# Four graph layers in one kernel: s_j through memory instead of products, another steady order, written-out ends

### What is the reference?

```python
def _L3(X, A, Wv, bv, aw, ab, Wk, bk):
    Xw = X @ Wv + bv
    sj = Xw @ aw[:d, 0]
    si = Xw @ aw[d:, 0]
    e = leaky_relu(sj[:, None, :] + si[:, :, None] + ab[0], 0.2)
    alpha_matrix = A * exp(e)
    transition = alpha_matrix / (sum(alpha_matrix, -1, keepdims=True) + 1e-12)
    H, Xk = 0, X
    for k in range(3):
        H = H + Xk @ Wk[k] + bk[k]
        Xk = einsum('bij,bjd->bid', transition, Xk)
    return relu(H)
x = layernorm(x + L0(x, adj)); x = layernorm(x + L1(x, adj))
x = layernorm(x + L2(x, mask, adj)); x = layernorm(x + L3(x, adj))
```

### Which lines change?

The products `ksj` go. SyncE sends the s_j columns of `ks` to a row of 256 numbers in memory (`ksjw`), waits for that, and reads the row back into all partitions of `sj_bc` (`ksj`); ScalarE's `kz` reads `sj_bc`. The products get other banks. Every engine's loop has another order of the same steps, and the iterations before and behind the loop are replaced by written-out sequences of their own for each engine. The splitting of the weights is cut into pieces (`hiK`, `loK`, ...) that stand in those sequences, some of the low parts now on GpSimd; two pairs of narrow weight products are merged. The numbers given to a step count pairs (from 0 on SyncE, from 1 on the other engines).

```diff
+        sj_bc, sj_row = sb("sj_bc", G, N), nc.dram_tensor("sj_row", [G, N], F32, kind="Internal").ap()
...
+            def do_ksjw(p):
+                sp.wait_ge(S["ks"], p + 1)
+                gate()
+                sp.dma_start(sj_row.rearrange("g n -> n g"), ks[:, :, 1], allow_slow_non_contiguous=True).then_inc(S["ksjw"], 16)
+            def do_ksj(p):
+                sp.wait_ge(S["ksjw"], 16 * (p + 1))
+                gate()
+                sp.dma_start(sj_bc[:].rearrange("p g n -> p (g n)"), sj_row.rearrange("g n -> (g n)").unsqueeze(0).broadcast_to([128, G * N])).then_inc(S["ksj"], 16)
...
+            with sp.Fori(8, pairs) as t:
+                do_Lx0T(t); do_LadjT1(t - 2); do_LadjT0(t); do_Lx0(t - 1); do_ksjw(t - 6); do_ksj(t - 6); do_Ladj3(t - 5)
+                do_Sy(t - 7); do_Lmask(t - 2); do_Ladj2(t - 2)
...
-                if on("ksj"):
-                    pe.wait_ge(S["ks"], n("ksj"))
-                    for g in range(G):
-                        mm = pe.matmul(bank_of("ksj")[:, g * N:(g + 1) * N], ks[:, g, 1:2].broadcast_to([128, 128]), ident[:], start=True, stop=True)
-                    mm.then_inc(S["ksj"], 1)
...
+            pRow(); pA(); pe.wait_ge(S["weights_lo"], WEIGHT["loM"]); pe.wait_ge(S["mXlo"], 1); do_mW1(1)
+            pe.wait_ge(S["weights_lo"], WEIGHT["loM"]); do_mW0(1); pe.wait_ge(S["mAlo"], 1); do_mA1(1); pe.wait_ge(S["mL0"], 1)
...
+            with pe.Fori(6, pairs) as t:
+                do_S1(t - 2); pe.wait_ge(S["aVlo"], t - 1); pe.wait_ge(S["eT10"], t - 3); do_S0(t - 2); pe.wait_ge(S["ks"], t - 4)
+                pe.wait_ge(S["kylo0"], t - 4); do_PV1(t - 3); pe.wait_ge(S["kylo1"], t - 4); do_PV0(t - 3)
+                pe.wait_ge(S["x11"], t - 2); do_aPV1(t - 1); do_aPV0(t - 1); do_mW0(t + 1); pe.wait_ge(S["x10"], t - 2)
+                do_v1(t - 2); do_out1(t - 3); do_out0(t - 3); pe.wait_ge(S["x00"], t - 2); do_y011(t - 4); do_aXT(t); do_kT(t - 4)
+                do_y010(t - 4); do_mW1(t + 1); do_Ty1(t - 4); do_Ty0(t - 4); do_v0(t - 2); do_aG(t); do_TT1(t - 4); do_TT0(t - 4)
+                do_mA0(t + 1); do_mA1(t + 1); pe.wait_ge(S["aXf"], t); do_x2T(t - 1); pe.wait_ge(S["ev0"], t - 2); do_T01(t - 2)
+                do_aS(t); pe.wait_ge(S["kH1"], t - 4); do_aV(t); do_q1(t - 1); do_k0(t - 1); do_kXT(t - 3); do_q0(t - 1)
+                pe.wait_ge(S["eq1"], t - 1); do_k1(t - 1); do_y20(t - 3); pe.wait_ge(S["ek0"], t - 1); do_y21(t - 3)
+                do_T11(t - 2); do_T10(t - 2); pe.wait_ge(S["eT01"], t - 2); do_T00(t - 2)
...
+                for g in range(G):
+                    act.activation(kl[:, g], sj_bc[:, g], ACT.Exp, bias=ks[:, g, 0:1])
+                    last = act.activation(kl5[:, g], sj_bc[:, g], ACT.Exp, bias=ks5[:, g:g + 1], scale=SLOPE)
```

More of the change, by code:

```diff
@@ L28 @@
 SLOPE = 0.2
[L31 to L58, removed]
-}
@@ L86 @@
-M00 T00 x01 E01 M01 T01 eT01 PV0 ohi0 olo0 out0 S1 x10 E10 M10 T10 eT10 x11 E11 T11 eT11 PV1 ohi1 olo1 hH1 hH2 hRs hN kXT kXhi
-kXlo ks y20 kylo0 Ty0 k1hi0 k1lo0 y21 kyhi1 kylo1 Ty1 k1hi1 k1lo1 TT1 ksj kz kE kW kNm kT kThi kTlo kH1 kH2 kRs yN""".split()
+BANK = {
[3 rows of a table added]
+}
+DONE = """Lx0T LadjT0 Lx0 LadjT1 Lmask Ladj2 Ladj3 Sy mXhi mXlo mAhi mAlo mE0 mL0 mA0 mW1 mE1 mL1 mA1 mH1 mH2 mR mN aR aXT aXhi aXlo aXf
+aG aGT aVhi aVlo aS aEx aP aPhi aPlo aPV0 aPV1 aH1 aH2 aRs aN x2T hXhi hXlo x2b ek0 k1 ek1 q0 eq0 q1 eq1 v0 ev0 v1 gM ex exs mix
@@ L208, in build @@
         block = ctx.enter_context(nc.Block())
[L210 to L220, removed]
         @block.sync
@@ new lines, in low, with loQ, loK, loW @@
+            def low(pair, src, index, after):
+                pool.wait_ge(S["weights_hi"], WEIGHT[after])
+                return pool.tensor_tensor(pair[1][index], src, as_f32(pair[0][index]), ALU.subtract)
+            def loQ():
+                low(Wqkv, wqkv_in[:, :, 0], (every, every, 0), "hiQ").then_inc(S["weights_pool"], 1)
+            def loK():
+                low(Wqkv, wqkv_in[:, :, 1], (every, every, 1), "hiK").then_inc(S["weights_pool"], 1)
+            def loW():
+                low(Wqkv, wqkv_in[:, :, 2], (every, every, 2), "hiW").then_inc(S["weights_pool"], 1)
@@ L440, in products_rows @@
                                   start=o == 0, stop=o == C - 1)
[L441 to L444 removed]
+                    for o in range(C):
+                        pe.matmul(bank_cols[:, (1 + c) * C:(2 + c) * C], wkv_in[:, o, c * 128:(c + 1) * 128], vec_in[:, 3:5, o],
+                                  start=o == 0, stop=o == C - 1)
                 for o in range(C):
@@ L710, in _, with transposes, node_part, mean_weights @@
-            program(pe, "tensor", step)
+            def transposes(name, src):
+                b = bank_of(name).rearrange("p (c g n) -> p c g n", c=C, g=G)
+                for c in range(C):
+                    for g in range(G):
+                        mm = pe.transpose(b[:, c, g], src[:, g, c * 128:(c + 1) * 128], ident[:])
+                return mm
+            def node_part(s, c, g):
+                return part(xT[s], slice(None), c, slice(g * N, (g + 1) * N))
+            def mean_weights(g):
+                for c in range(C):
+                    mm = product3(bank_of(f"m{g}")[:], node_part("m", c, g), part(Wm, every, c), c == 0, c == C - 1)
+                return mm
@@ new lines, in heads_qk, with heads_v @@
+            def heads_qk(name, i, half):
+                b = bank_of(name).rearrange("p (m n) -> p m n", m=2)
+                for m in range(2):
+                    col = (2 * half + m) * 128
+                    for c in range(C):
+                        mm = product3(b[:, m], part(Wqkv, slice(None), c, i, slice(col, col + 128)),
+                                      part(xT["h"], slice(None), c), c == 0, c == C - 1)
+                return mm
+            def heads_v(g):
+                for c in range(C):
+                    mm = product3(bank_of(f"v{g}")[:], node_part("h", c, g), part(Wqkv, every, c, 2), c == 0, c == C - 1)
+                return mm
@@ new lines, in heads_scores, with heads_transpose @@
+            def heads_scores(g):
+                for m in range(HEADS // 2):
+                    for odd, b in ((0, bank_of(f"Se{g}")), (1, bank_of(f"So{g}"))):
+                        rows = slice(64 * odd, 64 * odd + 64)
+                        mm = pe.matmul(b[:, m * N:(m + 1) * N], qT[rows, m, g * N:(g + 1) * N],
+                                       kT[rows, m, g * N:(g + 1) * N], start=True, stop=True)
+                return mm
+            def heads_transpose(g, i):
+                for m in range(4):
+                    mm = pe.transpose(bank_of(f"T{g}{i}")[:, m * N:(m + 1) * N], hs[:, g, 4 * i + m], ident[:])
+                return mm
@@ new lines, in heads_values, with heads_out @@
+            def heads_values(g):
+                b = bank_of(f"PV{g}")
+                for m in range(HEADS // 2):
+                    for odd in range(2):
+                        h = 2 * m + odd
+                        mm = pe.matmul(b[64 * odd:64 * odd + 64, m * N:(m + 1) * N],
+                                       hv[:, g, h * DH:(h + 1) * DH], pT[:, g, 4 * odd + m],
+                                       start=True, stop=True)
+                return mm
+            def heads_out(g):
+                for m in range(INNER // 128):
+                    mm = product3(bank_of("out")[:, g * D:(g + 1) * D], part(oT, every, g, m), part(Wo, every, m),
+                                  m == 0, m == INNER // 128 - 1)
+                return mm
@@ new lines, in hop_two, with hops_zero_one, hop @@
+            def hop_two(g):
+                for c in range(C):
+                    mm = product3(bank_of(f"y2{g}")[:, 0:D + 2], node_part("k", c, g), part(Wy2, every, c), c == 0, c == C - 1)
+                return mm
+            def hops_zero_one(g):
+                for c in range(C):
+                    mm = product3(bank_of(f"y01{g}")[:], node_part("k", c, g), part(Wy01, every, c), c == 0, c == C - 1)
+                return mm
+            def hop(g, columns, features):
+                return product3(bank_of(f"y01{g}")[:, columns], part(kT_, every, g), part(features, every, g), first=False, skip=True)
@@ new lines, in do_aXT, with do_aG, do_aV @@
+            def do_aXT(n):
+                transposes("aXT", x1).then_inc(S["aXT"], 1)
+            def do_aG(n):
+                pe.wait_ge(S["aXlo"], n)
+                for o in range(C):
+                    for c in range(C):
+                        mm = product3(bank_of("aG")[:, o * G * N:(o + 1) * G * N], part(A, every, c, slice(o * 128, (o + 1) * 128)),
+                                      part(xT["a"], every, c), c == 0, c == C - 1)
+                mm.then_inc(S["aG"], 1)
+            def do_aV(n):
+                for g in range(G):
+                    for c in range(C):
```

(263 more changed lines are left out.)

1371 lines of the change are left out of this document (542 added, 829 removed), and 13 rows, old and new, of tables (BANK, CLAIMED, PRODUCTS).

### What did one profiled run look like?

The page is one execution under the profiler, slowest core; times in us unless marked ns, Lnnn a source line. Parts: engine busy times, 40 slices in busy tenths (PEclk is TensorE's granted clock), DMA queues, the critical chain, the costliest instruction groups (busy, mean ns, idle before and its releaser), DMA issues.

```text
span 1140.5 us, 27652 instructions
## 1 busy us (share of the span) xinstructions
PE 1080.0 (95%) x8816; PEld 992.6 (87%) x8816; DVE 939.6 (82%) x3795; ACT 755.8 (66%) x2381; POOL 445.8 (39%) x746
## 2 busy tenths in 40 slices
PE   4497999999999999999999999999999999999994
PEld 4487999999999999999999999999999999999883
DVE  2667888888888888888888888888888888888763
ACT  2364777766667766666777766677766666777662
POOL 1453334443443444344333444433434344333211
PEclk8698999999999999999999999999999999999997
DMA  6111011111111111111111111111111111100000
GB/s 221 56 40 40 30 39 47 37 42 43 47 33 41 40 38 42 42 47 38 38 38 46 35 42 46 44 32 39 46 38 41 43 47 38 29 24 21 15 15 18
DMA packets 53674, 48.46 MB, mean 42 GB/s; under 512 B 13328, under 2 KB 49040, under 8 KB 53648
## 3 DMA queue, kind: packets, MB, share of 16 engines
q1 hardware_dynamic: 53648, 48.14, 14.2%
HBM read 39.73 MB, written 8.39 MB: 42 GB/s over the span
## 4 chain that ended last, share of the span: by engine, by line
PE 90%; DVE 5%; ACT 2%; issue 1%; DMA 0%; POOL 0%; SPq 0%; ACTq 0%; DVEq 0%; POOLq 0%
PE bank L416 23%; PE bank L418 22%; PE bank L417 22%; PE bank L519 5%; PE bank L535 5%; PE bank L526 5%; PE bank L487 4%; PE bank L637 2%; PE bank L655 1%; PE bank L687 1%; DMA work<-in_L_gnn_W 0%; DVE stats_k L1178 0%; DVE ksum L1159 0%; DVE msum L1053 0%; DVE h_k L1174 0%
## 5 line engine op out<-in xcount | busy, mean ns | idle before, releaser
L715 ACT ACTIVATE work<-bank 128x512 f32<-128x512 f32 x256 | 144.5, 622 | 9.5 <-PE bank L526 8.2
L416 PE MATMUL bank<-xT_h_hi,Wqkv_hi 128*128 128x256 f32 x512 | 149.8, 293 | 0.0
L418 PE MATMUL bank<-xT_h_hi,Wqkv_lo 128*128 128x256 f32 x512 | 144.1, 281 | 0.0
L417 PE MATMUL bank<-xT_h_lo,Wqkv_hi 128*128 128x256 f32 x512 | 143.9, 281 | 0.0
L388 POOL TENSOR_TENSOR ap<-ae,adj1T 128x256 f32<-128x256 f32 x32 | 23.6, 736 | 227.5 <-ACT ae L842 227.5
L782 ACT ACTIVATE work<-bank 128x512 f32<-128x512 f32 x32 | 19.2, 601 | 124.5 <-PE bank L418 124.5
L416 PE MATMUL bank<-Wy_hi,xT_k_hi 128*128 128x258 f32 (+1 forms) x256 | 94.5, 369 | 3.7 <-DVE xT_k_lo L988 1.5
L416 PEld LDWEIGHTS bank<-xT_h_hi,Wqkv_hi 128*128 128x128 f32 x512 | 96.6, 189 | 0.4 <-DVE xT_h_lo L1104 0.2
L417 PEld LDWEIGHTS bank<-xT_h_lo,Wqkv_hi 128*128 128x128 f32 x512 | 96.6, 189 | 0.0
L418 PEld LDWEIGHTS bank<-xT_h_hi,Wqkv_lo 128*128 128x128 f32 x512 | 96.5, 188 | 0.0
L418 PE MATMUL bank<-Wy_hi,xT_k_lo 128*128 128x258 f32 (+1 forms) x256 | 88.4, 345 | 0.0
(11 more groups left out here) (213 smaller groups left out, 4034.3 us busy)
## 6 DMA issues: line engine op xcount, KB each, us to landing
x0T<-in_x_T SPq DMA_DIRECT2D x32, 256.0 KB, 2.6
x<-in_x SPq DMA_DIRECT2D x32, 256.0 KB, 2.7
adj<-in_adj_rows SPq DMA_DIRECT2D x64, 128.0 KB, 2.0
out<-y SPq DMA_DIRECT2D x32, 256.0 KB, 2.2
adj0T<-in_adj_T SPq DMA_DIRECT2D x32, 128.0 KB, 2.2
adj1T<-in_adj_T SPq DMA_DIRECT2D x32, 128.0 KB, 2.0
work<-in_L_gnn_W_qkv SPq DMA_DIRECT2D x1, 1536.0 KB, 9.9
mrow<-in_nodemask SPq DMA_DIRECT2D x32, 32.0 KB, 2.4
```

The costliest lines, as they stand in the source:

```text
L416: pe.matmul(o, lhs[0], rhs[0], start=first, stop=False, skip_group_check=skip)
L417: pe.matmul(o, lhs[0], rhs[1], start=False, stop=False, skip_group_check=skip)
L418: return pe.matmul(o, lhs[1], rhs[0], start=False, stop=last, skip_group_check=skip)
L715: return act.activation(dst, src, ACT.Copy)
```

### How long did it take before?

| | before |
|---|---|
| median of 3 runs | 1143.49 us (1141.51 to 1143.96) |
| profiled execution | 1142.3 us, span 1140.5 us |
| granted TensorE clock, mean | 0.978 |
| busy PE / PEld | 1080.0 us (95%) / 992.6 us (87%) |
| busy DVE / ACT / POOL | 939.6 us (82%) / 755.8 us (66%) / 445.8 us (39%) |
| chain that ended last | PE 90%, DVE 5%, ACT 2%, issue 1%, DMA 0% |
| DMA | 53674 packets, 48.46 MB, 42 GB/s |

### What happened to the run time?

Change in run time: +19.9%.

The kernel after the change takes 1371.82 us (median of 4 runs, 1369.31 to 1372.24) against 1143.59 us before: a ratio of 1.1994, 95% interval 1.1975 to 1.2013. It is 228 us slower.

A forecast was written before the change was run, and what follows sets the result against it. The prediction took TensorE to bound the middle of the run. Savings of 14 + 8 + 20 = 42 us, with the transfers hidden, led from 1143.5 to about 1101 us, range 1080 to 1130.

The forecast's parts named there:

- the ends: Start and finish of the run: cutting up, sharing and interleaving the weight splits saves 20 us, a third of PE's idle time.
- The step that failed: In each pair: the two added DMA transfers in series run off PE and were counted as hidden, at no cost.
- The rival: Each pair: PE waits for VectorE or s_j's trip by 1.5 us, costing 48 us, ending at 1149; slower had chance 0.09.
- The products that spread s_j: On PE in each pair: removing these products frees 0.45 us, 14.4 us over 32 pairs.
- The joined runs of full-precision products: On PE in each pair: four runs between split products instead of seven save 0.24 us, about 8 us in all.
- The sum of 42 us: Whole kernel: total predicted gain, 14 from the products, 8 from joined full-precision groups and 20 from the ends.

### Why was the prediction wrong?

**The main cause.** Sending s_j through memory put two transfers in series, 13.2 us by the medians (8.6 for the write to a row in memory, 4.6 for the read back into all partitions), between the moment VectorE has s_j and the moment ScalarE takes its exponentials, for the same pair. All the later steps of that pair in layer 3, and VectorE's queue up to the next pair's s_j, hang on it, so it is part of a loop that closes once a pair. The new order leaves room for about 7 us in its steady part: with the trip at 4.8 us (the write taken from one partition, so with other numbers in the row) a pair takes 32.37 us, with 7.2 us (the write sent as 128 elements of 8 bytes) 32.73, and above that a pair grows by about a microsecond for each microsecond of trip: from 7.2 to 11.3 us of trip (128 elements of 4 bytes) it grows 4.51, from 11.3 to 13.2 it grows 2.09. With the row read back a second time, 2.9 us more, a pair grows 2.8 us more. So a pair takes 39.33 us in place of 32.96, 32 x 6.37 = 204 of the 228 us. The other 24 lie in the ends, as what is left of the time beside 32 such pairs: 113 us against 89. In the last 171 us the transfers stand on the chain with writes of 8.6 to 10.8 us, little other work is left to run beside them, and PE is busy for 99 us. The ends have less room than the loop: with 7.2 us of trip they still take 99 us, with 4.8 us 84, so that the kernel with 8-byte elements (1146.35 us) gains nothing on the one before.

**The step that failed** is the sentence that counted the two transfers as hidden because they run off TensorE: a term put at nothing, which measured 6.4 us a pair. That a transfer occupies no engine says nothing of what waits for it. The trace of the kernel before could have raised the doubt. There s_j was done at 419.27 us and the exponentials began 2.4 us later:

```profile
418.93 0.34 DVE L1070 TENSOR_SCALAR ks<-ks 128x2 f32<-128x2 f32 x1
421.67 0.37 ACT L858 ACTIVATE kl<-bank,ks 128x128 f32<-128x128 f32 x1 [1.02 <-PE bank L655]
```

Two transfers in series take 4 to 5 us by an estimate from that kernel's loads of each pair, whose medians to landing are 2.0 to 2.7 us. That would not have given the loss, since the new order hides a trip of 4.8 us. What decided was the 8.6 us of the write, and the kernel before has no write of that form. The question to ask was how many microseconds the new order puts between the last writer and the first reader of that row, and what each of the two transfers costs.

**The rival was the right one, with the wrong size.** The prediction named waits for s_j's trip, beside waits for VectorE, as the strongest way to a slower kernel, at 1.5 us a pair and 1149 us, with a chance of 9% for slower. It measured 6.4 us a pair. The prediction priced neither transfer, and the write was not an ordinary one: with its 256 elements of 4 bytes it takes 8.6 us, and 1 KB out of one partition takes 1.9 in the same place of the same queue. With that write alone exchanged for one that sends other numbers, the kernel took 1119.44 us, faster than before.

**Order and ends were not the cause.** With the products put back in the new order and the new ends the kernel took 1132.86 us, 0.9913 of the time before (0.9884 to 0.9942). With the trip alone put into the old order it took 1586.18 us: the old order hid still less of it.

**The other terms, where the trip is out of the way.** The products that spread s_j were counted at 14 us: the new order takes 32.80 us a pair with them and 32.37 without, 32 x 0.43 = 14, as predicted. The joined runs of full-precision products were counted at 8 us: with the products kept, the new order takes 32.80 us where the old took 32.96, 32 x 0.16 = 5, whatever in the new order it comes from. The ends were counted at 20 us: what is left beside 32 pairs fell from 89 to 83 or 84 us, 5 or 6. The denser start (42 us of PE busy in the first 60 for 30) does not come back as such; why so little of it does was not followed. The sum of 42 us was 24 even with a short trip (1119.44 us, one run).

**The clock adds to it.** TensorE waits 4.18 us in front of the transposes of the transition matrix, and the next products of 512 columns start 0.43 us apart instead of 0.23, eight of them before the distance shrinks again. These are on the same loop and cost about 1.6 us a pair, by an estimate of 8 x 0.20. The granted clock from 418 to 421 us, where these products stand, is 0.50, the lower of its two levels (1.2 of 2.4 GHz); over 400 to 600 us it is 0.94 where it was 1.00. With a trip of 4.8 or 7.2 us it is 1.00 again.

The Trainium skill, "DMA: Bandwidth & Descriptors", section "Anatomy of one DMA — SWDGE (gpsimd) path", gives about 2.0 us of fixed cost for one transfer, on another issuing path than SyncE's. The write out of one partition, 1.9 us, agrees with it; the one of 4-byte elements, 8.6 us, is four times that. The same page, "Rules for kernel authors", says that a strided last dimension becomes one descriptor per element; the traces agree in the count (66960 packets on the queue, 62992 when 31 writes send half the elements: 128 fewer a write), but the time does not go by that count (7.2 and 3.4 us for 128 each).

### What carries over to other kernels?

Work moved from a busy engine to a transfer is hidden only as far as the order as it stands leaves time between the last writer and the first reader for the whole trip: issue, write, second issue, read. Look for the loop that closes once an iteration and add the trip to it, before counting what the engine saves. Here a transfer's price went by its form (8.6, 3.4 and 1.9 us for writes of the same 1 KB): look up a row of the same form in a trace, or measure it, before taking the price of a plain load for it.

### What did the runs show of the hardware?

- Writing 1 KB from on-chip memory to a scratch row took 8.6 us as 256 elements of 4 bytes, 3.4 us as 128 elements of 8 bytes, both from 128 partitions, and 1.9 us from one partition. 128 elements of 4 bytes still took 7.2 us. In the slow write shown all packets are on record within 1.8 us of its issue, and 5.9 us pass behind them with none. Whether it is the size of 4 bytes or the place of the elements that costs is open.
- Reading the row back into 128 partitions landed in medians from 2.9 to 6.0 us; it was slowest where two loads were issued right behind it, and a second read directly after the first took 2.9 us in the turn shown.
- Behind a wait of 4.2 us in every pair the products ran at about half the rate for some 3 us, at a granted clock of 0.50, in a stretch in which PE was busy for 88% of the time (176.55 of 200 us).
